# First pass of a graph layer: the ScalarE queue takes the stores of m, the edge loads and two groups of single-row fetches; half the descriptor ring

## The edit

The stores of m and the loads of edge attributes (but the first three) are issued by ScalarE, the store ahead of the group's square. The sync engine fetches no rows. Two groups (207 and 411) have all four rows of every partition fetched singly by ScalarE, spread over the 171 groups from 5 and from 209; GpSimd fetches nothing for them. They land in a buffer of their own, `rows_act`. Their indices are turned to byte offsets by VectorE beforehand. The number of groups that fetch x stays 20. The ring for GpSimd's descriptors (`dynamic_dma_scratch_size`) is set to 8192, half of what it was.

```diff
+X_FLAT = 18
+ROWS = dict(first=5, turns=171, every=204)
+RING = 8192
...
-        by_row = early((GT - 1) * L)
+        taken[0] = max(taken[0], 2 * NPAD - X_FLAT * GE)
...
+        rows_at = row_groups(**ROWS)
+        rows_act = sb("rows_act", [P, GT * L])
+        ROW_BYTES = 4 * L
+        P1_bytes = P1_d.bitcast(U8).rearrange("n f -> (n f)")
...
@@ sync
-                if g % EA_GROUPS == EA_GROUPS - 1 and u + EA_SLOTS - 1 < EAU:
-                    load_ea(u + EA_SLOTS - 1)
                 sp.wait_ge(s_m, g + 1)
-                sp.dma_start(m_d[g, 0:r, 0:w], m_s[g % M_SLOTS][0:r, 0:w]).then_inc(s_mw[g % M_SLOTS], 16)
...
-                if 0 <= i < len(by_row_at) and n < ROW_GROUPS:
-                    load_rows(i, n)
@@ gpsimd
-                if g in xg_no:
+                if g in xg_no or g in rows_at:
                     continue
...
-                for k in range(1 if g in by_row_no else tiles(g)):
+                for k in range(tiles(g)):
@@ scalar
+            def fetch_rows(g, first, turns, every):
+                i, n = divmod(g - first, every)
+                if 0 <= i < len(rows_at) and n < turns:
+                    c = GT * rows_at[i]
+                    for p in range(P * n // turns, P * (n + 1) // turns):
+                        regs = [act.alloc_register(f"row{c + k}_{p}") for k in range(GT)]
+                        act.load(regs, idx[p:p + 1, c:c + GT])
+                        for k in range(GT):
+                            at = act.snap(regs[k], donate=True, min_val=0, max_val=(N - 1) * ROW_BYTES)
+                            row = P1_bytes[bass.ds(at, ROW_BYTES)].rearrange("(a f) -> a f", a=1)
+                            act.dma_start(rows_act[p:p + 1, k * L:(k + 1) * L].bitcast(U8), row).then_inc(s_row[i], 16)
+
             for g in range(NG):
                 r, w = rows(g), tiles(g) * L
                 act.wait_ge(s_m, g + 1)
+                act.dma_start(m_d[g, 0:r, 0:w], m_s[g % M_SLOTS][0:r, 0:w]).then_inc(s_mw[g % M_SLOTS], 16)
                 if g >= Q_SLOTS:
                     act.wait_ge(s_st, g - Q_SLOTS + 1)
                 act.activation(q_s[g % Q_SLOTS][0:r, 0:w], m_s[g % M_SLOTS][0:r, 0:w], ACT.Square).then_inc(s_q, 1)
+                u = g // EA_GROUPS + 1
+                if g % EA_GROUPS == EA_GROUPS - 1 and u + EA_SLOTS - 1 < EAU:
+                    load_ea(act, u + EA_SLOTS - 1)
+                if g == ROWS["first"]:
+                    act.wait_ge(s_byte, len(rows_at))
+                    table_written(act)
+                fetch_rows(g, **ROWS)
@@ vector
+            def row_offsets():
+                dve.wait_ge(s_idx, 16)
+                for g in rows_at:
+                    c = idx[:, GT * g:GT * (g + 1)]
+                    dve.tensor_scalar(c, c, ROW_BYTES.bit_length() - 1, None, ALU.logical_shift_left).then_inc(s_byte, 1)
...
+                elif g in rows_at:
+                    dve.wait_ge(s_mw[s], 16 * (g // M_SLOTS))
+                    dve.wait_ge(s_st, g - M_SLOTS + 1)
+                    dve.wait_ge(s_row[rows_at.index(g)], 16 * GE)
+                    dve.tensor_tensor(m_s[s], ps_m[place_m[g]], rows_act[:, :], ALU.add).then_inc(s_m, 1)
...
-    nc = bacc.Bacc("TRN2", target_bir_lowering=False, num_devices=1)
+    nc = bacc.Bacc("TRN2", target_bir_lowering=False, num_devices=1, dynamic_dma_scratch_size=RING)
```

More of the change, by code:

```diff
@@ L4 @@
 from concourse import mybir
-F32, I32, U32, BF16 = mybir.dt.float32, mybir.dt.int32, mybir.dt.uint32, mybir.dt.bfloat16
+F32, I32, U32, BF16, U8 = mybir.dt.float32, mybir.dt.int32, mybir.dt.uint32, mybir.dt.bfloat16, mybir.dt.uint8
 ALU, ACT, AX = mybir.AluOpType, mybir.ActivationFunctionType, mybir.AxisListType
@@ L29 @@
 LEAD = 3
-ROWS_FROM = 2
-ROW_GROUPS = 86
+X_FLAT = 18
+ROWS = dict(first=5, turns=171, every=204)
+RING = 8192
 COUNT_SETS = 2
@@ L300, in build, with row_groups @@
         assert max(ahead_at) < GF - 2 and min(ahead_at) >= AHEAD + 1
[L301 to L304, removed]
+        def row_groups(first, turns, every):
+            return [first + every * (i + 1) - 2 for i in range(GF // every) if first + every * (i + 1) - 2 < GF]
+        rows_at = row_groups(**ROWS)
+        assert len(set(rows_at) | set(xg_at)) == len(rows_at) + xg_n
+        rows_act = sb("rows_act", [P, GT * L])
+        ROW_BYTES = 4 * L
+        P1_bytes = P1_d.bitcast(U8).rearrange("n f -> (n f)")
+        assert ROW_BYTES & (ROW_BYTES - 1) == 0 and N * ROW_BYTES < 1 << 31
         rng = sb("rng", [P, 2 * GC])
@@ L365, in build @@
         s_ea = [sem(f"s_ea{i}") for i in range(EA_SLOTS)]
-        s_row = [sem(f"s_row{i}") for i in range(len(by_row_at))]
+        s_byte = sem("s_byte")
+        s_row = [sem(f"s_row{g}") for g in rows_at]
         s_eam = sem("s_eam")
@@ L464, in table_written, with load_ea @@
                 eng.wait_ge(s_p1w[b % ROW_SLOTS], slot_count(b, row_parts, ROW_SLOTS))
+        def load_ea(eng, u):
+            if u >= EA_SLOTS:
+                eng.wait_ge(s_eam, EA_GROUPS * (u - EA_SLOTS + 1))
+            a = u * EA_GROUPS * HALF
+            n = min(EA_GROUPS * HALF, GF * HALF - a)
+            eng.dma_start(ea_s[u % EA_SLOTS][:, 0:n], ea_main[:, a:a + n]).then_inc(s_ea[u % EA_SLOTS], 16)
         x_parts = [sum(row_parts(b) for b in range(c * XL, min(NB, c * XL + XL))) for c in range(NXL)]
@@ L501, in load_ranges @@
                                  dst[end - EB:end].rearrange("(g e) -> g e", g=1)).then_inc(s_grp, 16)
[L503 to L508, removed]
             for b in range(NB):
@@ L517, in _ @@
                     if b == min(XL + u, NB - 1):
[L518 to L532, removed]
+                        load_ea(sp, u)
             for g in range(NG):
-                u = g // EA_GROUPS + 1
-                if g % EA_GROUPS == EA_GROUPS - 1 and u + EA_SLOTS - 1 < EAU:
-                    load_ea(u + EA_SLOTS - 1)
                 sp.wait_ge(s_m, g + 1)
-                r, w = rows(g), tiles(g) * L
-                sp.dma_start(m_d[g, 0:r, 0:w], m_s[g % M_SLOTS][0:r, 0:w]).then_inc(s_mw[g % M_SLOTS], 16)
                 if g == LOAD:
@@ L549, in _ @@
                     sp.dma_start(rng_row[:, :], range_d.rearrange("(a c) p -> a (c p)", a=1)).then_inc(s_rngl, 16)
-                i, n = divmod(g - ROWS_FROM, ROWS_EVERY)
-                if 0 <= i < len(by_row_at) and n < ROW_GROUPS:
-                    load_rows(i, n)
                 for i in ahead_at.get(g, []):
@@ L960, in _ @@
                 piece()
+            row_offsets()
             def turned_ranges():
@@ L1060, in gathered_before @@
             def gathered_before(g):
-                return 16 * sum(1 if i in by_row_no else tiles(i) for i in range(g % M_SLOTS, g + 1, M_SLOTS) if i not in xg_no)
+                return 16 * sum(tiles(i) for i in range(g % M_SLOTS, g + 1, M_SLOTS) if i not in xg_no and i not in rows_at)
             for g in range(NG):
@@ L1072, in _ @@
                                       b1_bc.unsqueeze(1).to_broadcast([P, GT, L]), ALU.add).then_inc(s_m, 1)
+                elif g in rows_at:
[3 more added lines that the diff above has]
+                    dve.tensor_tensor(m_s[s], ps_m[place_m[g]], rows_act[:, :], ALU.add).then_inc(s_m, 1)
                 else:
                     dve.wait_ge(s_gat[s], gathered_before(g))
[L1075 to L1082, removed]
+                    dve.tensor_tensor(m_s[s][0:r, 0:w], ps_m[place_m[g]][0:r, 0:w], m_s[s][0:r, 0:w], ALU.add).then_inc(s_m, 1)
                 if g in ranges:
```

## What the kernel has to compute

```python
h = jnp.maximum(_layernorm(x, axis=-1), 0.0)
row, col = (edge_index[0], edge_index[1])
h = jnp.concatenate([x[row], bcol[row], edge_attr], axis=1)
h = jax.nn.relu(_bn(h @ W1 + b1, g1, be1))     # _bn: mean and variance over all edges
ssum = jax.ops.segment_sum(h, col, num_segments=x.shape[0])
...                                             # mean per node, W2, _bn, relu, W3, relu, plus x
```

## Baseline

| | |
|---|---|
| median of 3 runs | 2830.57 us (2826.0 to 2833.74) |
| profiled execution | 2834.07 us, span 2832.4 us |
| first pass in the span | about 100 to 2100 us |
| POOL busy | 1740.0 us, 61% |
| PE busy | 2263.2 us, 80% |
| ACT busy | 972.7 us, 34% |
| DMA, mean | 262 GB/s |
| mean granted TensorE clock | 0.911 of full speed |

### Its profile

The page is one execution under the profiler, slowest core; times in us unless marked ns, Lnnn a source line. Parts: engine busy times, 40 slices in busy tenths (PEclk is TensorE's granted clock), DMA queues, the critical chain, the costliest instruction groups (busy, mean ns, idle before and its releaser), DMA issues. The chain is left out here.

```text
span 2832.4 us, 39414 instructions
## 1 busy us (share of the span) xinstructions
PE 2263.2 (80%) x12138; PEld 879.0 (31%) x12138; DVE 1399.9 (49%) x2303; ACT 972.7 (34%) x1601; POOL 1740.0 (61%) x1838
## 2 busy tenths in 40 slices
PE   4687767758777787877877878777679999999989
PEld 3322212212222222222222222222143334434449
DVE  6422222353333333333333333333258998988868
ACT  4422222222222222222222222222245555655646
POOL 7777777777777777777777777777732222222210
PEclk9988999978899988888998898899979999999999
DMA  9677777768777777777777777777759999999956
GB/s 286 211 246 248 247 240 248 261 216 291 240 255 247 250 249 248 241 254 243 261 245 241 256 245 245 245 252 246 228 172 340 348 350 340 343 346 333 341 197 171
DMA packets 273158, 741.18 MB, mean 262 GB/s; under 512 B 47735, under 2 KB 101541, under 8 KB 272944
## 3 DMA queue, kind: packets, MB, share of 16 engines
q1 hardware_dynamic: 192224, 526.86, 52.5%
q0 software_dynamic: 77856, 210.89, 25.4%
q10 hardware_dynamic: 2864, 0.86, 0.1%
HBM read 501.63 MB, written 236.81 MB: 261 GB/s over the span
## 5 line engine op out<-in xcount | busy, mean ns | idle before, releaser
L644 POOL DMA_INDIRECT sums<-P_d,late x1569 | 1486.4, 947 | 479.2 <-issue 465.7
L1381 PE MATMUL psum<-late,sums 128*128 128x512 f32 x1660 | 935.9, 689 | 279.7 <-DVE sums L1082 268.4
L1082 DVE TENSOR_TENSOR sums<-psum,sums 128x1024 f32<-128x1024 f32 x392 | 478.9, 1222 | 1283.8 <-DMA sums<-P_d,late 1246.3
L732 ACT ACTIVATE sums<-sums 128x1024 f32<-128x1024 f32 x416 | 438.8, 1055 | 1490.5 <-DVE sums L1082 1478.3
L1381 PEld LDWEIGHTS psum<-late,sums 128*128 128x128 f32 x1660 | 313.8, 210 | 894.2 <-DVE sums L1082 456.4
L1125 DVE TENSOR_TENSOR late<-late,psum 128x1024 f32<-128x1024 f32 (+1 forms) x407 | 482.4, 1211 | 34.4 <-DMA late<-m_d 31.9
L1324 PE MATMUL psum<-sums,ones 128*32 128x512 f32 x830 | 483.9, 668 | 7.2 <-ACT sums L732 7.2
L1327 PE MATMUL psum<-sums,ones 128*32 128x512 f32 x830 | 483.9, 668 | 0.0
L1325 PE MATMUL psum<-sums,ones 128*32 128x512 f32 x830 | 483.9, 668 | 0.0
L1326 PE MATMUL psum<-sums,ones 128*32 128x512 f32 x830 | 483.8, 668 | 0.0
L673 POOL TENSOR_TENSOR late<-dst_f,iota 128x384 f32<-128x384 f32 (+1 forms) x139 | 115.3, 830 | 382.3 <-PE psum L1493 378.1
(11 more groups left out here) (217 smaller groups left out, 1989.8 us busy)
## 6 DMA issues: line engine op xcount, KB each, us to landing
m_d<-sums SPq DMA_DIRECT2D x415, 512.0 KB
late<-m_d SPq DMA_DIRECT2D x406, 512.0 KB, 5.5
sums<-in_ea_main SPq DMA_DIRECT2D x103, 512.0 KB
sums<-P_d,late POOLq DMA_INDIRECT x1569
sums<-P_d SPq DMA_DIRECT2D x1536, 1.0 KB
P_d<-sums SPq DMA_DIRECT2D x24, 512.0 KB, 3.3
nodes<-in_x SPq DMA_DIRECT2D x24, 256.0 KB, 6.7
late<-in_x SPq DMA_DIRECT2D x24, 256.0 KB, 3.2
```

The source lines that it names most:

```text
L644: pool.indirect_dma_start(out=m_s[s][0:r, k * L:(k + 1) * L], out_offset=None, in_=P1_d, in_offset=bass.IndirectOffsetOnAxis(ap=idx[0:r, G ...
L732: act.activation(q_s[g % Q_SLOTS][0:r, 0:w], m_s[g % M_SLOTS][0:r, 0:w], ACT.Square).then_inc(s_q, 1)
L1082: dve.tensor_tensor(m_s[s][0:r, 0:w], ps_m[place_m[g]][0:r, 0:w], m_s[s][0:r, 0:w], ALU.add).then_inc(s_m, 1)
L1381: ins = pe.matmul(ps_m[place_m[g]][:, 2 * i * L:2 * (i + 1) * L], ea[:, i * P:(i + 1) * P], W1c[:, :], start=True, stop=g not in xg_no, sk ...
```

## On the chip

Change in run time: +0.27%.

The changed kernel takes 2838.34 us (median of 19 runs, 2831.97 to 2843.17), the kernel before 2830.3 us (20 runs beside them): ratio 1.0027, 95% interval 1.002 to 1.0034, so 7.6 us slower (5.7 to 9.6). The profiled execution took 2842.99 us, with a span of 2841.2 us.

The account below looks back on a forecast made before the run. The first pass was taken as bound by GpSimd's indirect fetches, 1569 at 1.25 us (1965.6 us). Four more add 5 us, with ScalarE's work, the sync engine's and the ring at nothing: 2835 us, range 2824 to 2852 us.

Parts of the forecast that it names:

- four more row fetches: First pass, GpSimd: 8 fetches given up instead of 12, so 4 more at 1.25 us, +5 us on the path.
- the halved ring: GpSimd's descriptor ring: should cost nothing while only a few fetches are in flight; no row showed how full it runs.
- a small wait on every fetch: Halved ring makes GpSimd wait for descriptors, some 0.04 us per fetch, about 2890 us; chance of slower by any way 0.30.
- ScalarE was off the path: First pass, ScalarE: squares 439 us, stores 154 us, 1024 rows 507 us, together 1100 of 1965 us, off the path.
- the rival of a ScalarE too slow for its DMA work: Register loads and dynamic DMA issues cost ScalarE about twice the sync engine's, about 2890 us; chance of slower by any way 0.30.
- freeing the sync engine: First pass: the sync engine's removed row work is off the path; that engine itself waits 740.2 us for VectorE.

## Review

### Why the prediction was right, and what its sum left out

The forecast was 2835 us (2824 to 2852), slower by 5 us but within 0.3%; measured were 2838.34 us, slower by 7.6 us, also within 0.3%, if narrowly (0.27%, interval 0.20 to 0.34%). The mechanism held. The forecast was 2.6 us short, about the size of a term that its sum had put at nothing; its range of 28 us would have covered a much larger one.

**Main cause: GpSimd issues four more row fetches, each 1.25 us on the path.** The prediction held that the first pass runs at the pace of GpSimd's indirect fetches, 947 ns of work and 0.30 us of issue gap each, and that only their count matters: two groups of four now do without GpSimd where four groups of three did, so 1573 fetches stand in place of 1569, for 5 us. The count and the unchanged 948 ns are in the profile after. With a third group fetched by row, which brings the count back to 1569, the changed kernel fell from a ratio of 1.0027 to 1.0009, that is by 5.1 us; the same step at a ring of 12288 took it from 1.0018 to 0.9997, 5.9 us. In neither step do the two intervals overlap; the medians give 5.7 and 3.7 us, so each is good to a microsecond or two. With no group fetched by row, 1581 fetches, it rose to 1.006. The stretches of P1 fetches were 1962.1, 1968.7 and 1977.3 us for 1569, 1573 and 1581 fetches at the same ring. This term was right.

All eight profiles side by side, in us. The last column is by the ratio of all runs, the others are of one profiled execution:

| kernel | ring | fetches of P1 | first starts | last starts | behind it | time against before |
|---|---|---|---|---|---|---|
| before | 16384 | 1569 | 110.06 | 2074.44 | 758.0 | 0 |
| before | 8192 | 1569 | 113.42 | 2075.58 | 753.1 | -0.3 |
| before | 4096 | 1569 | 118.71 | 2080.91 | 750.1 | +6.5 |
| changed, three groups by row | 12288 | 1569 | 111.42 | 2074.01 | 756.4 | -0.8 |
| changed, three groups by row | 8192 | 1569 | 112.61 | 2074.74 | 751.4 | +2.5 |
| changed, two groups | 12288 | 1573 | 110.95 | 2079.07 | 750.7 | +5.1 |
| changed, two groups | 8192 | 1573 | 113.59 | 2082.31 | 758.9 | +7.6 |
| changed, none by row | 8192 | 1581 | 112.82 | 2090.15 | 755.3 | +17.0 |

The start of the last fetch follows the count and the early stops, and the time follows it within about 2 us. The stretch behind it, nearly all of it the second pass, scatters by 9 us from one execution to the next in no order, which is why the times alone resolve so little.

**The term that was missed: the halved ring, about 2 us.** The prediction put the shorter ring at nothing while few fetches are in flight, said that no row showed how full it runs, and kept as its rival a small wait on every fetch, to about 2890 us. What happened is neither. GpSimd stops once, for 2.8 to 3.7 us, behind the 56th of its 80 early fetches of x. All four kernels with a ring of 8192 have this stop in their profile; the kernel before with the ring alone halved is one of them. Neither kernel with 12288, nor the kernel before, has it. The first fetch of P1 started at 112.6 to 113.6 us with 8192 and at 110.1 to 111.4 us with more, 2.3 us apart in the mean. That is less than the stop, in part because with 12288 the first fetch of P1 waits 1.0 us for the store of the table instead. In time, the ring of 8192 against a larger one cost -0.3, +2.5 and +3.4 us by the ratios in the three pairs of kernels that differ in it alone, 1.9 us in the mean (0.1, 3.4 and 1.4 us by the medians); none of them is clear of its own interval, so the stop is shown and its price in the time is not. What makes the price credible is the ring of 4096, where two stops of 6.2 and 3.6 us put the first fetch of P1 8.6 us back and the kernel took 6.5 us more (1.0012 to 1.0033). So 5.1 to 5.9 us for the count and about 2 us for the ring make 7 to 8 us, against 7.6 us measured. The rival's own figure was a little off as well: 0.04 us on each of 1573 fetches is 63 us, and with the 5 us of the count 2898 us, not 2890.

**What the stop waits for shows in the packets; why it stands there is open.** In the six stops of the five profiles with a ring of 8192 or 4096, the last packet of the fetches issued so far lands 1.2 to 1.5 us before GpSimd goes on, and none is left on its way. Few were: at the 56th fetch 54 had landed when GpSimd stopped, at the 28th 24, where the DMA engines had no pause (busy share 1.05 from 41 to 47 us) and the landing, and with it the stop of 6.2 us, took longer. The other stops, 2.8 to 3.7 us, are about as long as the 2.9 us that a fetch at the end of the pass took from the end of its issue to its use. That the lag stays at 1.2 to 1.5 us while the stops last from 2.8 to 6.2 us speaks for a wait for these landings, though no run varied it by itself. A ring full of unfinished work it is not.

By the position, a ring of 8192 is used up once after 56 fetches and one of 4096 after 28. But the same estimate would have the ring of 12288 stop behind the 85th fetch and that of 4096 at every 28th. Neither did: from the first fetch of P1 on, no gap of this size appears in any trace. All stops stand among the 80 fetches of x, none among those of P1. The load of the DMA engines is not what sets them apart: their busy share was 0.73 from 60 to 90 us of the changed kernel, with the stop, and 0.74 over the fetches of P1, without one. Whether the shorter rows of x matter, or something that GpSimd does between the two kinds of fetch, was not tried.

**ScalarE was off the path, as the sum had it.** The prediction estimated 0.5 us for each single row and 1100 of 1965 us in all. Four rows took 1.50 us to issue and some 0.6 us of register load ahead, 0.5 us a row as estimated, and a store 0.38 us. The sum left out the edge loads, 100 of 0.43 us. Stores, edge loads and 256 turns of 2.1 us make an estimated 740 us of issues, and the squares 439 us; in part they run beside each other. With the stores, the edge loads and 1536 single rows on ScalarE, the fetch count of before and a ring of 12288, the kernel measured 0.9997 (0.9988 to 1.0006) of the kernel before, so all of it together costs at most 1.7 us. So the rival of a ScalarE too slow for its DMA work falls, and so does any gain from freeing the sync engine: it had been waiting anyway.

### What to carry to other kernels

Where one engine issues back to back and the trace names no wait but its own issue gap, count its instructions: 4 more at 1.25 us gave 5.1 to 5.9 us here by the ratios, while some 1500 DMA issues that moved between two queues with time to spare gave nothing. A change that frees memory by shrinking a ring or a buffer gets a line of its own in the sum: look for its stops over the whole trace, since here they stood only in the first 90 us and none in the steady state. When a change has several small parts, cross them (count and ring here), since the medians of 11 runs cannot resolve 2 us in 2830 us, but the start times of instructions in the trace can.

### What was not expected of the hardware

- A halved descriptor ring costs GpSimd one stop of 2.8 to 3.7 us behind the 56th indirect fetch, a quartered one two stops, of 6.2 us behind the 28th and 3.6 us behind the 56th, and nothing in the 1569 fetches that follow (1962.2 us with either, 1964.4 us in the kernel before).
- At such a stop GpSimd goes on only 1.2 to 1.5 us after the last packet of all fetches issued so far has landed, with only two to four of them still on their way when it stopped.
- Some 2050 DMA issues on ScalarE's queue, about 0.4 us each (415 stores, 100 edge loads, 1536 single rows), left the time as it was (0.9997, 0.9988 to 1.0006).
